# Down projection of the FFNs with the tokens in the partitions, and the ring banks of the bias attention moved to fit

## What was changed

The down projection takes the hidden values as the stationary side, a block of 128 tokens at a time, and the down weights as the moving side, so that its result has the tokens in the partitions and is added from PSUM bank 6 as it is. The copy of y and its transposes are gone. Bank 7 becomes the bank in which the first FFN's normed sum is transposed. That norm is moved from VectorE to GpSimd. Program order changes on all engines: on VectorE the end of chunk n-1 and the residual of chunk n+1 stand ahead of the first hidden product of chunk n; on TensorE the attention output is transposed one chunk earlier, and the projection follows the first gate product; GpSimd makes the bias sum two chunks ahead, after the power. In the bias attention the ring has banks 4, 5 and 7 and the sums bank 6, and its first jobs wait for seven of the eight chunks.

```diff
@@ -916,8 +916,8 @@
     f.att, f.xb, f.xc, f.x2, f.xn, f.xnT = att, tiles(xb), [tiles(xc0), tiles(xc1)], tiles(x2), tiles(xn), xnT
     if not second:
         f.attT, f.xe = more[0], tiles(more[1])
-    gate, h, y = cut(hidden_room, (2 * CH, NH * CH, CH))
-    f.gate, f.h, f.y = gate.rearrange("p (j t) -> p j t", j=2), h.rearrange("p (j t) -> p j t", j=NH), y
+    gate, h = cut(hidden_room, (2 * CH, NH * CH))
+    f.gate, f.h = gate.rearrange("p (j t) -> p j t", j=2), h.rearrange("p (j t) -> p j t", j=NH)
     small = [cut(stats[:, k, :], (TPC * 6, TPC * 2, TPC, TPC)) for k in range(2)]
     (f.stat, f.mv, f.ve, f.rstd), (f.stat2, f.mv2, f.ve2, f.rstd2) = [
         (st.rearrange("p (t s) -> p t s", t=TPC), mv.rearrange("p (t s) -> p t s", t=TPC), ve, rstd) for st, mv, ve, rstd in small]
...
@@ -1077,14 +1077,24 @@
             pool.wait_ge(f.var2_ready, n + 1)
             pool.tensor_tensor(f.rstd2[:, :], f.ve2[:, :], g.expo[:, 0:TPC], ALU.pow).then_inc(f.rstd2_ready, 1)
 
+        def end_normal(n):
+            pool.wait_ge(f.rstd2_ready, n + 1)
+            if not known(n, 1):
+                pool.wait_ge(f.xe_T, n)
+            for t in range(TPC):
+                ins = pool.tensor_scalar(f.xe[:, t, :], f.x2[:, t, :], f.mv2[:, t, 0:1], f.rstd2[:, t:t + 1], ALU.subtract, ALU.mult)
+            ins.then_inc(f.xe_ready, 1)
+
         def body(n, i):
-            if not is_last(n):
-                with_bias(n + 1)
             if not second and not known(n, 1):
                 end_rstd_of(n - 1)
+                end_normal(n - 1)
             if not is_last(n):
                 rstd_of(n + 1)
-
+            if n + 2 < NC:
+                with_bias(n + 2)
+
+        with_bias(1)
         run(body)(pool)
 
     @block.scalar
...
@@ -1102,7 +1112,7 @@
 
         def end_back(n):
             act.wait_ge(f.xe_T, n + 1)
-            act.copy(g.xnT[:, ds(n * CH, CH)], f.psA).then_inc(f.xeT_ready, 1)
+            act.copy(g.xnT[:, ds(n * CH, CH)], f.psF).then_inc(f.xeT_ready, 1)
 
         def silu(n, j):
             act.wait_ge(f.gate_mm, n * NH + (j + 1))
...
@@ -1111,17 +1121,14 @@
             act.activation(f.gate[:, j % 2, :], f.psG[j % 2], ACT.Silu).then_inc(f.silu_done, 1)
 
         def body(n, i):
-            silu(n, 0)
             if not is_last(n):
                 att_back(n + 1)
-            silu(n, 1)
-            silu(n, 2)
-            act.wait_ge(f.y_mm, n + 1)
-            act.copy(f.y[:, :], f.psY).then_inc(f.y_ready, 1)
+            for j in range(NH):
+                silu(n, j)
+            if not second and not known(n, 1):
+                end_back(n - 1)
             if not is_last(n):
                 normal_back(n + 1)
-            if not second and not known(n, 1):
-                end_back(n - 1)
 
         run(body)(act)
 
...
@@ -1173,37 +1180,29 @@
 
         def end(n, i):
 
-            dve.wait_ge(f.y_T, n + 1)
+            dve.wait_ge(f.y_mm, n + 1)
             if not known(n, 1):
                 dve.wait_ge(f.x_kept, n * 16)
                 if not second:
                     dve.wait_ge(f.xe_ready, n)
-            dve.tensor_tensor(f.x2[:, :, :], f.tiles(f.psF), f.xc[i][:, :, :], ALU.add).then_inc(f.x2_ready, 1)
+            dve.tensor_tensor(f.x2[:, :, :], f.tiles(f.psY), f.xc[i][:, :, :], ALU.add).then_inc(f.x2_ready, 1)
             if not second:
                 dve.wait_ge(f.x2_ready, n + 1)
                 stats(f.x2, f.stat2, f.stats2_done)
                 variance(n, f.stat2, f.mv2, f.ve2, f.stats2_done, f.aggr2_done, f.var2_ready)
 
-        def end_normal(n):
-            dve.wait_ge(f.rstd2_ready, n + 1)
-            if not known(n, 1):
-                dve.wait_ge(f.xe_T, n)
-            norm(f.xe, f.x2, f.mv2, f.rstd2, f.xe_ready)
-
         def body(n, i):
-            hidden(n, 0)
             if not known(n, 1):
                 end(n - 1, 1 - i)
             if not is_last(n):
                 middle(n + 1, 1 - i)
-            hidden(n, 1)
+            hidden(n, 0)
             if not is_last(n):
                 middle_variance(n + 1)
+            hidden(n, 1)
             hidden(n, 2)
             if not is_last(n):
                 normal(n + 1, 1 - i)
-            if not second and not known(n, 1):
-                end_normal(n - 1)
 
         run(body)(dve)
         end(NC - 1, 1)
...
@@ -1212,10 +1211,7 @@
     def _(pe):
         def att_transposed(n):
             pe.wait_ge(f.att_loaded, (n + 1) * 16)
-            if not known(n, 1):
-                pe.wait_ge(f.xc_ready, n)
-                if not second and not known(n, 2):
-                    pe.wait_ge(f.silu_done, n * NH - (NH - 1))
+            pe.wait_ge(f.xc_ready, n)
             for t in range(TPC):
                 ins = pe.transpose(f.psA[:, t * P:(t + 1) * P], f.att[:, t * P:(t + 1) * P], g.identf[:, :])
             ins.then_inc(f.att_T, 1)
...
@@ -1237,23 +1233,26 @@
                 ins = pe.transpose(f.psT[:, t * P:(t + 1) * P], f.xn[:, t, :], g.identf[:, :])
             ins.then_inc(f.xn_T, 1)
 
-        def end_transposed(n, middles):
+        def end_transposed(n):
 
             pe.wait_ge(f.xe_ready, n + 1)
-            pe.wait_ge(f.xc_ready, middles)
             if not known(n, 1):
                 pe.wait_ge(f.xeT_ready, n)
             for t in range(TPC):
-                ins = pe.transpose(f.psA[:, t * P:(t + 1) * P], f.xe[:, t, :], g.identf[:, :])
+                ins = pe.transpose(f.psF[:, t * P:(t + 1) * P], f.xe[:, t, :], g.identf[:, :])
             ins.then_inc(f.xe_T, 1)
 
-        def y_transposed(n):
-            pe.wait_ge(f.y_ready, n + 1)
+        def down(n):
+
             if not known(n, 1):
                 pe.wait_ge(f.x2_ready, n)
             for t in range(TPC):
-                ins = pe.transpose(f.psF[:, t * P:(t + 1) * P], f.y[:, t * P:(t + 1) * P], g.identf[:, :])
-            ins.then_inc(f.y_T, 1)
+                for j in range(NH):
+                    if t == 0:
+                        pe.wait_ge(f.h_ready, n * NH + (j + 1))
+                    ins = pe.matmul(f.psY[:, t * P:(t + 1) * P], f.h[:, j, t * P:(t + 1) * P], g.wdT[:, j * P:(j + 1) * P],
+                                    start=j == 0, stop=j == NH - 1)
+            ins.then_inc(f.y_mm, 1)
 
         def gate_and_up(n, j, between=lambda: None):
             if not (known(n, 1) and j < 2):
...
@@ -1266,30 +1265,19 @@
 
         def body(n, i):
             pe.wait_ge(f.xnT_ready, n + 1)
-            gate_and_up(n, 0)
-            if not known(n, 1):
-                y_transposed(n - 1)
-            if not second and not is_last(n):
-                att_transposed(n + 1)
-            gate_and_up(n, 1, lambda: None if is_last(n) else projected(n + 1))
+            gate_and_up(n, 0, lambda: None if is_last(n) else projected(n + 1))
+            gate_and_up(n, 1)
             gate_and_up(n, 2)
-            if not known(n, 1):
-                pe.wait_ge(f.y_ready, n)
-            for j in range(NH):
-                pe.wait_ge(f.h_ready, n * NH + (j + 1))
-                ins = pe.matmul(f.psY, g.wdT[:, j * P:(j + 1) * P], f.h[:, j, :], start=j == 0, stop=j == NH - 1)
-            ins.then_inc(f.y_mm, 1)
+            if not second and not known(n, 1):
+                end_transposed(n - 1)
+            down(n)
             if not is_last(n):
                 normal_transposed(n + 1)
-            if second and not (isinstance(n, int) and n + 2 >= NC):
+            if n + 2 < NC:
                 att_transposed(n + 2)
-            if not second and not known(n, 1):
-                end_transposed(n - 1, NC if is_last(n) else n + 2)
-
-        if second:
-            att_transposed(1)
+
+        att_transposed(1)
         run(body)(pe)
-        y_transposed(NC - 1)
 
 
 
...
@@ -1394,8 +1382,8 @@
         t_done, pv_done, o_out = sem("b_transposed"), sem("b_pv"), sem("b_o_out")
         act_out, dve_out = sem("b_ring_out_act"), sem("b_ring_out_dve")
         psS = [g.ps[:, 0:T], g.ps[:, T:2 * T]]
-        psR = [g.ps[:, 2 * T + k * CH:2 * T + (k + 1) * CH] for k in range(3)]
-        psO = g.ps[:, 3 * T + CH:4 * T]
+        psR = [g.ps[:, k * CH:(k + 1) * CH] for k in (4, 5, 7)]
+        psO = g.ps[:, 3 * T:3 * T + CH]
         psY = [psR[2], psO]
         TILES2 = 2 * NQ
         NCH = CHUNKS_BEFORE[GROUPS]
...
@@ -1790,7 +1778,7 @@
                         ring_free(vector, count)
                         transposed(i, par, s, at, dst)
 
-            pe.wait_ge(ffn1.xeT_ready, T // CH)
+            pe.wait_ge(ffn1.xeT_ready, NC - 1)
             pe.wait_ge(w_loaded, 48)
             for k in range(JOBS):
                 if k >= 3:
```

More of the change, by code:

```diff
@@ L930, in ffn_buffers @@
         sem("f_xn_T"), sem("f_xnT"), sem("gate_mm"), sem("up_mm"), sem("silu_done"), sem("h_ready"))
-    f.y_mm, f.y_ready, f.y_T, f.x2_ready, f.x_kept = sem("y_mm"), sem("y_ready"), sem("y_T"), sem("x2_ready"), sem("x_kept")
+    f.y_mm, f.x2_ready, f.x_kept = sem("y_mm"), sem("x2_ready"), sem("x_kept")
```

## What the kernel has to compute

```python
def _L0_ffn_ref(x, w_gate, w_up, w_down):      # hidden 384, int weights times 1/127
    gate = jnp.einsum('bsd,hd->bsh', x, wg)
    up = jnp.einsum('bsd,hd->bsh', x, wu)
    h = jax.nn.silu(gate) * up
    return jnp.einsum('bsh,dh->bsd', h, wd)

x = L0_attn_a_x                                # (4, 1024, 128)
x = x + _L0_attn_a_ref(_layernorm(x), Wqkv, Wo, bo)             # 16 heads of 8, rope, causal
x = x + _L0_ffn_ref(_layernorm(x), w_gate, w_up, w_down)
x = x + _L0_attn_b_ref(_layernorm(x), Wq, Wk, Wv, Wo, bo, rel)  # 16 heads of 64, bias, causal
x = x + _L0_ffn_ref(_layernorm(x), w_gate, w_up, w_down)
```

## Baseline

| | before |
|---|---|
| time, median of 3 | 1844.21 us |
| profiled execution | 1842.8 us, span 1841.0 us |
| PE busy over the span | 1747.0 us (95%) |
| DVE, ACT, POOL busy | 1239.4, 1115.0, 613.9 us |
| 547 to 633 us: PE, DVE, ACT, POOL busy, granted clock | 77.25, 61.48, 28.39, 22.84 of 86.00 us, 1.00 |
| 1758 to 1838 us: PE, DVE, ACT, POOL busy, granted clock | 71.18, 45.81, 21.97, 14.57 of 80.00 us, 1.00 |
| ACT copy of y, 128x512, line 1120 | 586 ns each, 8 times in each FFN |
| transposes of y, line 1255 | 32 in each FFN |
| POOL bias sum, 128x512, line 1069, second FFN | 1267 ns each |
| POOL power for the norm, line 1074, second FFN | 1019 ns each |

### Profiler output for the unedited kernel

The page is one execution under the profiler, slowest core; times in us unless marked ns, Lnnn a source line. Parts: engine busy times, 40 slices in busy tenths (PEclk is TensorE's granted clock), DMA queues, the critical chain, the costliest instruction groups (busy, mean ns, idle before and its releaser), DMA issues. The chain is left out here.

```text
span 1841.0 us, 35195 instructions
## 1 busy us (share of the span) xinstructions
PE 1747.0 (95%) x11897; PEld 939.3 (51%) x11897; DVE 1239.4 (67%) x3009; ACT 1115.0 (61%) x2607; POOL 613.9 (33%) x955
## 2 busy tenths in 40 slices
PE   6789999999988889999999999999999999999888
PEld 3323333333334456666666666666666666666543
DVE  6888888888827756666666666666566666666564
ACT  5448788887873365566566566566566566566422
POOL 6613322332332233333333333333333333333311
PEclk9779999999999999999999999999999999999999
DMA  4501111111101100000000000000000000000011
GB/s 125 158 2 46 39 32 46 46 32 39 29 27 46 41 21 12 13 24 12 13 24 13 14 23 12 18 19 13 22 15 12 24 13 12 24 13 13 19 40 41
DMA packets 57152, 54.62 MB, mean 30 GB/s; under 512 B 7570, under 2 KB 50354, under 8 KB 56982
## 3 DMA queue, kind: packets, MB, share of 16 engines
q1 hardware_dynamic: 56566, 51.18, 9.6%
q10 hardware_dynamic: 416, 1.25, 0.2%
HBM read 36.84 MB, written 11.56 MB: 26 GB/s over the span
## 5 line engine op out<-in xcount | busy, mean ns | idle before, releaser
L1532 POOL TENSOR_SCALAR room<-room,b_rden 128x256 f32<-128x256 f32 (+7 forms) x512 | 376.5, 749 | 720.0 <-DVE b_rden L1620 720.0
L1566 ACT ACTIVATE room<-room,b_neg_max 128x256 f32<-128x256 f32 (+7 forms) x512 | 394.0, 772 | 246.9 <-DVE b_neg_max L1613 246.9
L1613 DVE CUSTOM_DVE_ANT_0 room<-ps,band 128x256 f32<-128x256 f32 (+7 forms) x512 | 359.9, 754 | 151.5 <-PE ps L1721 106.2
L724 DVE TENSOR_REDUCE row_max<-ps 128x1 f32<-128x512 f32 (+2 forms) x576 | 361.2, 682 | 58.8 <-PE ps L784 55.7
L686 ACT ACTIVATE probs<-ps 128x512 f32<-128x512 f32 (+3 forms) x768 | 320.9, 506 | 66.3 <-PE ps L806 63.3
L1730 PE MATMUL ps<-identf,room 128*128 128x128 f32 x2304 | 316.1, 280 | 11.6 <-ACT pair_qk L1556 2.0
L1730 PEld LDWEIGHTS ps<-identf,room 128*128 128x128 f32 x2304 | 252.9, 141 | 108.8 <-issue 56.6
L1721 PE MATMUL ps<-pair_qk 64*128 64x512 f32 (+3 forms) x1536 | 292.8, 507 | 2.8 <-DVE b_neg_max L1613 2.8
L1630 DVE COPY probsT<-ps 128x256 f32<-128x256 f32 (+2 forms) x256 | 137.0, 540 | 106.1 <-PE ps L1730 106.1
L784 PE MATMUL ps<-stack 64*128 64x128 bf16 (+2 forms) x1280 | 182.6, 274 | 8.4 <-DVE row_max L724 5.6
L806 PE MATMUL ps<-stack 64*128 64x512 bf16 (+3 forms) x768 | 180.6, 330 | 1.5 <-ACT probs L686 0.6
(11 more groups left out here) (181 smaller groups left out, 1933.6 us busy)
## 6 DMA issues: line engine op xcount, KB each, us to landing
band<-bias_rows_dram SPq DMA_DIRECT2D x64, 128.0 KB, 2.1
stack<-qk_parts_dram SPq DMA_DIRECT2D x64, 96.0 KB
qk_parts_dram<-room SPq DMA_DIRECT2D x6, 768.0 KB, 4.8
stack<-qk_parts_dram SPq DMA_DIRECT2D x64, 64.0 KB
bias_rows_dram<-bias_rows_once_dram SPq DMA_DIRECT2D x16, 192.0 KB, 3.8
w_pair<-L_attn_b_Wq SPq DMA_DIRECT2D x33, 64.0 KB, 1.9
w_pair<-L_attn_b_Wk SPq DMA_DIRECT2D x33, 64.0 KB, 2.0
w_pair<-L_attn_b_Wv SPq DMA_DIRECT2D x33, 64.0 KB, 2.0
```

The source lines that it names most:

```text
L724: dve.reduce_max(dst, src, AX.X).then_inc(p1_max, 1)
L1532: pool.tensor_scalar(p, p, rden[:, slot, k, h:h + 1], 1.0, ALU.mult, ALU.mult).then_inc(norm_done, 1)
L1566: act.activation(p, p, ACT.Exp, bias=mneg[:, slot, k, h:h + 1], scale=-1.0, accum_out=den[:, slot, k, h:h + 1]).then_inc(exp_done, 1)
L1613: dve.tensor_tensor_reduce(out=sc[slot][:, h, lo:lo + w], in0=psS[h][:, lo:lo + w], in1=band[par][:, h, T - w:T], scale=1.0, scalar=-LOW, ...
```

## On the chip

New time over old: 0.9919, so faster.

| | before | after |
|---|---|---|
| time, median | 1844.37 us | 1829.71 us (1829.42 to 1829.94, 4 runs) |
| ratio | 1 | 0.9919, 95% interval 0.9902 to 0.9936 |
| profiled execution, its span | 1842.8, 1841.0 us | 1829.42, 1827.7 us |
| PE busy | 1747.0 us | 1743.8 us |
| DVE, ACT, POOL busy | 1239.4, 1115.0, 613.9 us | 1223.8, 1105.3, 636.0 us |

The kernel is 14.7 us faster; the forecast was 21 us (1823 us, range 1816 to 1831). TensorE is busy 3.2 us less in a span that is 13.3 us shorter, so three quarters of the gain is idle time that closed, not work that went. The two profiled executions differ by 13.3 us and the medians by 14.7.

What follows compares the result with a forecast made beforehand. TensorE was to set the chunks' pace: 18.6 us saved there and about 2 us each at the hand-over and the end, 22 in all, one kept back for unseen waits, giving 1823 us, range 1816 to 1831.

Steps and rivals of the forecast that it cites:

- TensorE would set the pace: Feed-forward chunks: TensorE's work bounds them, 9.75 us in the second stage (1.0 less), 10.6 in the first (1.65 less).
- the moved ring banks cost nothing: Bias attention's ring: its moved banks add no time and keep jobs clear of the bank VectorE still reads.
- a narrow pass costs 0.116 us: Down projection: each load with its 128-column pass takes 0.116 us, so 24 take 2.8 us, no cheaper than 2.57.
- The slower outcome of 1854 us: Down projection: narrow passes wait full 0.19 us loads, 4.6 us in all, every chunk ends later; chance of slower 0.03.
- the multiplication by seven: Both feed-forward stages: seven chunk savings each, 7 x 1.0 + 7 x 1.65 = 18.6 us.
- The hand-over to the bias attention and the kernel's end: After each stage's last chunk: copy, transposes and a reordering saved, about 2 us each.
- The first FFN's norm of the sum on GpSimd: First feed-forward stage: GpSimd's norm of xe takes an estimated 1.5 to 2 us and fits in its idle time.

## Looking back

### Why the direction was right and the size too large

**What made the kernel faster.** The new program order did, not the narrower down projection. In a chunk of the second FFN VectorE took the first hidden product, then added the last chunk's result and the next chunk's residual; the variance, the power on GpSimd and the norm followed, the norm ended at 1784.4 us, a microsecond after TensorE was done, and TensorE idled. The change puts both sums ahead of the first hidden product, and with them the variance ahead of the second, and a chunk takes 9.88 us instead of 10.76. With VectorE's order alone put back, the changed kernel took 10.76 us a chunk again. With the token form of the down projection alone, in the old order, the kernel took 1844.05 us, ratio 0.9996 (0.9986 to 1.0005), and its chunks were as long as before. With the new order and the old wide down projection it took 1830.06 us, ratio 0.9918, against the change's 0.9919. In the first FFN, where the chunks gave 7.88 us, the part of VectorE's order is not shown by itself: with it put back, TensorE waited 3.96 us a chunk for GpSimd's norm of the sum, and a chunk took up to 17.06 us.

**What the early order does, and what no run tried.** A late norm met GpSimd's bias sum of 1.27 us and took 2.06 us; an early variance lets GpSimd do the power and the bias sum first, and the norm takes 1.11. In the kernel before, the last norm of each FFN has no bias sum beside it, with VectorE's order and everything else as in the other chunks:

```profile
1823.70 2.74 PE L1280 MATMUL ps<-pair_parts,w_downT 128*128 128x512 f32 x6
...
1825.33 1.12 DVE L1145 TENSOR_SCALAR x_normT<-x_normT,f_stats 128x128 f32<-128x128 f32 x4 [0.53 <-POOL f_stats L1074]
...
1826.50 0.66 PE L1237 MATMUL ps<-identf,x_normT 128*128 128x128 f32 x4
```

TensorE does not idle there, and the interval is 9.82 us instead of 10.76, and 11.33 instead of 12.26 in the first FFN. So keeping GpSimd's bias sum off the norm, in the old order and with the wide down projection, might have given 0.94 us a chunk in the second FFN, as much as the whole change, and 0.93 of the 1.49 us in the first. No run moved the bias sum alone; this rests on one interval of each FFN.

**The claim that TensorE would set the pace** at 9.75 and 10.6 us a chunk came out at 9.88 and 10.77. In the second FFN the parts are the ones named: six wide products, a stall for the last hidden product (0.41 us idle), twenty narrow passes in 2.31 us, and the transposes and copy. The claim that the moved ring banks cost nothing held too: from the first scores of the bias attention to the second FFN's first gate product it is 1110.32 us before and 1110.29 after.

**The claim that a narrow pass costs 0.116 us** and not a full load of 0.19 us held: 20 loads took 2.31 us. The slower outcome of 1854 us, which hung on the full load time, did not come. That figure does not follow from the forecast's own terms either: twenty passes at 0.19 us are 1.5 us more than 2.3, which makes the chunks 11.25 and 12.1 us, 0.5 longer than before in the second FFN but 0.15 shorter in the first, and the time some 1845 to 1850 us. The Trainium skill, in "TensorE: Matmul & The Clock Gate", section "LDWEIGHTS (loading the stationary operand)", puts a load at its columns divided by 1.2 in nanoseconds, an estimate of 107 ns for 128 columns. The measured pace of a load with its pass, 116 ns, is near that, while each single load stands in the trace with 190 ns; a pass of 128 columns alone is also about 0.11 us (a quarter of the 0.43 for 512), so these rows do not tell which of the two sets the pace.

**The step that failed was the multiplication by seven**: 7 x 1.0 and 7 x 1.65, 18.6 us for the chunks of both FFNs. Measured were 12.0 us: 7.88 and 4.31 between the norms of chunks 1 and 7, 0.14 gained in the first chunk of the first FFN and 0.36 lost in that of the second. About 2.0 us of the missing 6.6 are size, as a chunk gained 1.49 and 0.88 us; the rest is count. A stage of eight chunks has seven such intervals, and two of them are unlike the others. The last took only 11.33 and 9.82 us before, because no bias sum is left to run beside VectorE's norm (in the second FFN 1.12 us there, 2.06 elsewhere). The first has no earlier chunk's end on VectorE, so TensorE idled only 0.62 us there before, and in the change the narrow products wait 0.76 us for the last hidden product instead of 0.41: in the second FFN from the first gate product to the next norm's transposes 8.50 us before and 8.86 after, but 7.73 with the new order and the wide down projection. In the first FFN, with the clock's dip in both profiles, it is 17.19 and 17.05 us from the front transposes. So the full gain came some five times in each stage and not seven.

**The hand-over to the bias attention and the kernel's end** were put at about 2 us each. The hand-over gave 2.50 us. The end gave 0.99: the copy and two sets of transposes went, but the last down projection went from 2.74 us (1833.52 to 1836.26) to 3.51 us (1820.72 to 1824.23), as only four narrow instructions cover the wait for the last hidden product, where the wide form covers it fully. The forecast had this wait in its chunk and left it out at the end.

**The first FFN's norm of the sum on GpSimd** was put at 1.5 to 2 us and took 3.14, four pieces of 0.79 us each. It fitted, barely: in the steady chunks the weight loads behind it came 0.51 us late and no matrix product was delayed, and TensorE idled for it once, 0.22 us in the last chunk. With that norm back on VectorE the chunk took 11.28 us, so two thirds of the gain in this FFN (0.98 of 1.49) do not need it. The rest comes mostly from the place of its transposes: in the change they fill TensorE's wait for the last hidden product, and with them late TensorE idles 0.41 us there.

**The token form under the new order** is a mixed good. In the second FFN it costs 0.38 us a chunk (9.88 against 9.50 for the wide form), in the first it saves 0.55 (10.77 against 11.32), and it shortens the hand-over from 19.86 to 17.32 us; in sum 1829.7 and 1830.1 us, no difference that these runs can tell.

The changed kernel finishes the three products of a token block before it begins the next block in the same bank. The Trainium skill, "PSUM — Partial Sum Buffer", section "The four PSUM rules", says that two accumulation groups open at once in the same bank and quadrant cannot both start with the clearing flag. No run here shows it.

### What to carry to other kernels

When a matrix engine idles at the end of each round, follow the chain that ends there to its first step in another engine's program order before counting the work that a rewrite removes: here the order of a few steps on VectorE held the 0.88 us a chunk of the second FFN, and 0.43 us a chunk less work on TensorE was worth nothing by itself. Then look at what runs on other engines beside the last step of that chain: a sum on GpSimd nearly doubled the norm. Splitting a wide product into narrow ones also shrinks what hides a late input: four of six instructions stood ahead of the wait in the wide form, four of twenty-four in the narrow one. And count the rounds to which a saving applies: the first and the last of a pipeline have other neighbours, and their lengths stand in the trace.

### What the runs showed of the hardware that was not expected

- VectorE's norm of four 128x128 pieces took 2.06 us with GpSimd's bias sum beside it and 1.11 us without. The extra time is all in one piece: the first took 1.29 us, as long as the bias sum of 1.27, and the others 0.33 each. The Trainium skill, "GPSIMD Engine Reference", section "Specifications", says that GpSimd shares its SBUF interfaces with VectorE, with contention where a VectorE instruction is in a 2-port mode or has two SBUF inputs; the trace agrees that the two collide, and does not show the mode.
- GpSimd took 0.79 us for a tensor_scalar of 128x128 with two per-partition scalars, where VectorE took about 0.34 us and less per piece when alone.
- The granted clock fell from 1.00 to 0.50, the 1.2 GHz level, for a little over 3 us around 543 us, behind a stretch in which TensorE idled 0.34, 0.57 and 0.80 us in turn. It did so in the second profile of the kernel before and not in the first, with the same program and the same idle times; it cost about 1.5 us. A difference of that size between two single profiles is not to be explained by the code.
- With TensorE idle 3.96 us in each chunk of the first FFN (the run with VectorE's old order), the clock was down to 0.66 over a stretch of 10 us, and a chunk took up to 17.06 us.
